# GpSimd paced by semaphores instead of buffer clears, and the b2 term in two rounds, in a two-pass mixture-of-experts and attention kernel

**Profile.** How to read it: one execution, slowest core, us unless ns; L and a number is a source line. 1 busy time by engine, 2 the same in 40 slices (tenths; PEclk the granted TensorE clock), 3 DMA queues, 4 the chain that set the end, 5 groups by cost and what they waited for, 6 DMA issues and landing times.

```text
span 777.1 us, 12990 instructions
## 1 busy us (share of the span) xinstructions
PE 519.2 (67%) x3164; PEld 445.3 (57%) x3165; DVE 443.4 (57%) x1272; ACT 350.2 (45%) x760; POOL 564.4 (73%) x683
## 2 busy tenths in 40 slices
PE   4368943999899996684335863499997999910000
PEld 3253333999799995363232653399997999810000
DVE  6989030555557777486874878155563667732222
ACT  3453411666566664685215743156663666610000
POOL 3388877777527777888888888777770677777765
PEclk9999985999999999795566955699998999965555
DMA  7993113566546674111111111256654666542221
GB/s 263 437 391 129 44 47 110 184 208 195 178 149 202 201 200 130 48 46 42 41 51 42 48 45 41 80 169 201 208 174 128 186 199 203 162 142 65 67 61 51
DMA packets 54165, 108.14 MB, mean 139 GB/s; under 512 B 12561, under 2 KB 19953, under 8 KB 53233
## 3 DMA queue, kind: packets, MB, share of 16 engines
q1 hardware_dynamic: 37744, 74.13, 28.1%
q0 software_dynamic: 16384, 33.59, 15.1%
HBM read 51.00 MB, written 56.62 MB: 138 GB/s over the span
## 4 chain that ended last, share of the span: by engine, by line
PE 42%; POOL 34%; issue 9%; DMA 6%; SPq 6%; DVE 1%; ACT 1%; POOLq 0%; DVEq 0%; ACTq 0%
PE PS L1154 19%; POOL YG L495 16%; POOL xs L472 14%; PE PS L1055 10%; PE PS L1164 10%; POOL spread L446 4%; PE PS L1256 3%; SPq L334 2%; DMA b<-b_p 2%; DMA xrow<-xs 1%; DMA xs<-U,row 1%; DMA YG<-ys,row 1%; PE PS L1257 1%; SPq L324 1%; PE PS L1242 1%
## 5 line engine op out<-in xcount | busy, mean ns | idle before, releaser
L495 POOL DMA_INDIRECT YG<-ys,row x256 | 250.8, 980 | 113.5 <-issue 70.5
L472 POOL DMA_INDIRECT xs<-U,row x256 | 258.9, 1011 | 91.5 <-issue 83.1
L1154 PE MATMUL PS<-W,xT 128*128 x768 | 186.9, 387 | 0.0
L854 DVE TENSOR_SCALAR glulin<-PS 128x512 f32<-128x512 f32 x96 | 66.4, 692 | 152.1 <-PE PS L1164 107.6
L1154 PEld LDWEIGHTS PS<-W,xT 128*128 128x128 f32 x768 | 141.5, 194 | 17.1 <-issue 1.0
L561 ACT ACTIVATE yrow<-PS 128x512 f32<-128x512 f32 x96 | 57.5, 598 | 112.6 <-PE PS L1164 112.6
L1164 PEld LDWEIGHTS PS<-W,hidT 128*128 128x128 f32 x768 | 100.5, 192 | 11.3 <-issue 6.5
L1164 PE MATMUL PS<-W,hidT 128*128 x768 | 102.0, 276 | 4.8 <-ACT hidT L569 4.8
L900 DVE SCALAR_TENSOR_TENSOR X<-YG,wtop,X 128x128 f32<-128x128 f32 x160 | 43.6, 346 | 78.9 <-DMA YG<-ys,row 78.9
L1055 PE MATMUL PS<-ident,xrow 128*128 128x128 f32 x384 | 59.8, 281 | 42.3 <-DMA xrow<-xs 42.3
L867 DVE SCALAR_TENSOR_TENSOR hid<-glulin,swish 128x512 f32<-128x512 f32 x96 | 66.5, 693 | 15.6 <-ACT swish L565 14.8
(11 more groups left out here) (162 smaller groups left out, 682.0 us busy)
## 6 DMA issues: line engine op xcount, KB each, us to landing
xrow<-xs SPq DMA_DIRECT2D x96, 256.0 KB
ys<-yrow SPq DMA_DIRECT2D x96, 256.0 KB, 2.1
xs<-YG SPq DMA_DIRECT2D x6, 2048.0 KB, 15.0
W<-in_w12T SPq DMA_DIRECT2D x1, 6144.0 KB, 32.3
xs<-U,row POOLq DMA_INDIRECT x256
YG<-ys,row POOLq DMA_INDIRECT x256
out<-X SPq DMA_DIRECT2D x8, 256.0 KB, 2.6
X<-in_x SPq DMA_DIRECT2D x4, 256.0 KB, 3.8
```

Of the source, the lines that this page charges most:

```text
L472: pool.indirect_dma_start(out=xs[c], out_offset=bass.IndirectOffsetOnAxis(ap=row[:, i:i + 1], axis=0), in_=U[:, (c * CT + t) * H:(c * CT + ...
L495: pool.indirect_dma_start(out=YG[:, t * TOPK + k, :], out_offset=None, in_=ys[c], in_offset=bass.IndirectOffsetOnAxis(ap=row[:, i:i + 1], ...
L854: v.tensor_scalar(glu[:, s, :].rearrange("p (q f) -> p q f", q=GT), h1[:, 0], LIMIT, None, ALU.min).then_inc(glu_ready, 1)
L1154: last = te.matmul(h1, xT[:, s, q * P:(q + 1) * P], W[:, bass.ds(es[q], 2 * H)], start=True, stop=True)
```

**Old kernel.**

| | us |
|---|---|
| median of 3 runs | 779.44 |
| lowest to highest | 779.4 to 781.62 |
| the profiled execution's own time | 778.84 |
| its span in the profile | 777.1 |
| busy: PE, PEld | 519.2, 445.3 |
| busy: DVE (VectorE) | 443.4 |
| busy: ACT (ScalarE) | 350.2 |
| busy: POOL (GpSimd) | 564.4 |

**Task.**

```python
def ffn(x):                                  # x: layernorm of the residual stream
    t = x * rsqrt(mean(x * x, -1) + EPS) * norm_scale
    g = t @ gate_w.T + gate_b                # 32 logits for each token
    vals, idx = top_k(g, 4)
    w = softmax(vals, -1)
    combine = zeros((T, 32)).at[arange(T)[:, None], idx].add(w)
    h1 = einsum('th,efh->tef', t, w1) + b1
    h = swiglu(h1)                           # min/clip at 7, sigmoid(1.702 glu), lin + 1
    out = einsum('tef,ehf->th', h * combine[:, :, None], w2) + combine @ b2
    return x + out

x = x + 0.5 * ffn(layernorm(x))
x = x + attention(layernorm(x))              # q, k: softmax over 128 after two projections
x = x + 0.5 * ffn(layernorm(x))
```

**Patch.** The clears are taken out. GpSimd waits instead, ahead of chosen transfers, for semaphores that the other engines raise as they go: in scatter 0 for routing of chunk 1 (`mask_ready`), the preparation of `W` (`w_ready`) and b2 (`keep_to_front`), in gather 1 and scatter 2 for attention and routing of the chunk beside them (`keep_to_attention`). `add_b2` handles 16 tiles in one piece, in two pieces for each expert layer, with its operand in buffers of the experts. That of the second layer moves behind the second `experts`, for both chunks, between the combine of phase 2 and that of phase 3.

```diff
--- before.py
+++ after.py
@@ -166,7 +166,6 @@
         base = sb("base", [P, NE])
         where = sb("where", [P, CT * NE])
         pos = sb("pos", [P, PAIRS], I32)
-        spread = sb("spread", [P, 256])
         pos_a = sb("pos_a", [P, PAIRS], I32)
         pos_b = sb("pos_b", [P, PAIRS], I32)
         row = sb("row", [P, NCHUNK * PAIRS], I32)
@@ -184,6 +183,8 @@
         vext = sb("vext", [P, 2, 2, H + 2])
         qT = hidT[:, 1].rearrange("p (s n) -> p s n", s=2)
         kvd = sb("kvd", [P, 2, KVW])
+        weightsT = [[glulin[:, 0].rearrange("p s n -> p (s n)"), glulin[:, 1].rearrange("p s n -> p (s n)")],
+                    [xT[:].rearrange("p s n -> p (s n)"), hidT[:].rearrange("p s n -> p (s n)")]]
         drec = sb("drec", [P, 2, NHEAD])
         ctxs = sb("ctxs", [P, 2, H])
 
@@ -212,7 +213,6 @@
         zero_ready = sem("zero_ready")
         filled = [sem(f"filled{c}") for c in range(NCHUNK)]
         const_step = sem("const_step")
-        rested = sem("rested")
         chain = sem("chain")
         stats_done = [sem(f"stats_done{c}") for c in range(NCHUNK)]
         var_ready = sem("var_ready")
@@ -372,7 +372,7 @@
             for c in range(NCHUNK):
                 for g in range(NCG):
 
-                    sp.wait_ge(b2_added, NCHUNK * NRG + c * NRG + (g + 1) * CG // GT)
+                    sp.wait_ge(b2_added, NCHUNK + c + 1)
                     sp.wait_ge(combined, PAIRS * (NCHUNK + c) + CG * TOPK * (g + 1))
                     t = c * CT + g * CG
                     sp.dma_start(out_v[c * NCG + g], X[:, t * H:(t + CG) * H].rearrange("p (t h) -> p t h", h=H))\
@@ -438,22 +438,33 @@
                 elif k > 1:
                     pool.wait_ge(multiplied, f * (NGF + 2) + k - 1)
 
-            rests = [0]
-
-            def rest():
-                wait_count(pool, rested, rests[0])
-                rests[0] += 1
-                g.memset(spread[:], 0.0).then_inc(rested, 1)
-
-            def keep_even(phase, i):
-
-                first, stop = {0: (8, 48), 3: (0, 54), 2: (0, 52)}[phase]
-                if first <= i < stop:
-                    rest()
-                elif i == stop and phase == 0:
-                    pool.wait_ge(b2_added, NCHUNK * NRG)
-                elif i == stop:
-                    pool.wait_ge(counted, NCHUNK + (1 if phase == 3 else 2))
+            def keep_to_front(i):
+
+                if 20 <= i < 32 and (i - 20) % 3 == 0:
+                    pool.wait_ge(mask_ready, NRG + (i - 20) // 3 + 1)
+                elif 36 <= i < 36 + NE // 2:
+                    pool.wait_ge(w_ready, i - 35)
+                elif i == 54:
+                    pool.wait_ge(b2_copied, 2)
+                elif i == 58:
+                    pool.wait_ge(b2_done, 1)
+                elif i == 61:
+                    pool.wait_ge(b2_added, 1)
+
+            def keep_to_attention(c, i):
+
+                ph = NCHUNK + c
+                k, part = divmod((i - 9 - 2 * c) * 355 // 100, 10)
+                if 0 <= k <= NB + 1 and part < 4:
+                    pool.wait_ge(qkv_turned, c * (NB + 2) + k + 1)
+                elif 2 <= k <= NB + 2:
+                    pool.wait_ge(ctx_kv_done, c * (NB + 1) + k - 1)
+                elif i == 47 or i == 49:
+                    pool.wait_ge(logits_done, ph * NRG + (i - 45) // 2)
+                elif 53 <= i < 53 + 2 * NRG and i % 2:
+                    pool.wait_ge(mask_ready, ph * NRG + (i - 51) // 2)
+                elif i == 61:
+                    pool.wait_ge(counted, ph + 1)
 
             def scatter(ph):
                 c = ph % NCHUNK
@@ -468,13 +479,15 @@
                     for k in range(TOPK):
                         if c:
                             keep_to_experts(ph // NCHUNK, 0, t * TOPK + k)
+                        elif ph:
+                            keep_to_attention(1, t * TOPK + k)
+                        else:
+                            keep_to_front(t * TOPK + k)
                         i = c * PAIRS + t * TOPK + k
                         pool.indirect_dma_start(
                             out=xs[c], out_offset=bass.IndirectOffsetOnAxis(ap=row[:, i:i + 1], axis=0),
                             in_=U[:, (c * CT + t) * H:(c * CT + t + 1) * H], in_offset=None,
                         ).then_inc(scattered[c], 16)
-                        if c == 0:
-                            keep_even(ph, t * TOPK + k)
 
             def gather(ph):
                 c = ph % NCHUNK
@@ -491,13 +504,13 @@
                     for k in range(TOPK):
                         if c == 0:
                             keep_to_experts(ph // NCHUNK, 1, t * TOPK + k)
+                        elif ph == 1:
+                            keep_to_attention(0, t * TOPK + k)
                         i = c * PAIRS + t * TOPK + k
                         pool.indirect_dma_start(
                             out=YG[:, t * TOPK + k, :], out_offset=None,
                             in_=ys[c], in_offset=bass.IndirectOffsetOnAxis(ap=row[:, i:i + 1], axis=0),
                         ).then_inc(gathered[t % 2], 16)
-                        if ph == 1:
-                            keep_even(NCHUNK + ph, t * TOPK + k)
 
             for f in range(2):
                 for c in range(NCHUNK):
@@ -621,19 +634,20 @@
 
             sweep(act, 0, NE // 2, 0, shifted_w1)
 
-            def add_b2(ph0, stop_ph):
-                for n in range(ph0 * NRG, stop_ph * NRG):
-                    act.wait_ge(b2_turned, n + 1)
-                    wait_count(act, b2_done, n - 1)
-                    a.activation(xT[:, n % 2, :], TP[n % 2], ACT.Copy).then_inc(b2_copied, 1)
-
-            add_b2(0, NCHUNK)
+            def add_b2(f):
+                for c in range(NCHUNK):
+                    act.wait_ge(b2_turned, f * NCHUNK + c + 1)
+                    for i in range(2):
+                        a.activation(weightsT[c][i], PS[:, 2 * i:2 * i + 2, :].rearrange("p b n -> p (b n)"), ACT.Copy)\
+                            .then_inc(b2_copied, 1)
+
+            add_b2(0)
             experts(0)
             for c in range(NCHUNK):
                 attention(c, NCHUNK + 2 * c)
                 route(NCHUNK + c, NCHUNK + 2 * c + 1)
-                add_b2(NCHUNK + c, NCHUNK + c + 1)
             experts(1)
+            add_b2(1)
 
 
         @block.vector
@@ -871,7 +885,7 @@
                         adding.stats()
 
                 if f == 0:
-                    dve.wait_ge(b2_added, NCHUNK * NRG)
+                    dve.wait_ge(b2_added, NCHUNK)
                 dve.wait_ge(base_done, CT * (f * NCHUNK + 1))
                 for k in range(4):
                     step(k, k % 2)
@@ -887,7 +901,8 @@
             def combine(ph, first, stop):
 
                 c = ph % NCHUNK
-                dve.wait_ge(b2_added, (ph + 1) * NRG)
+                if ph != NCHUNK:
+                    dve.wait_ge(b2_added, ph // NCHUNK * NCHUNK + NCHUNK)
                 for t0 in range(first, stop, 2):
                     for r in range(2):
                         dve.wait_ge(gathered[r], 16 * TOPK * ((ph * CT + t0) // 2 + 1))
@@ -999,31 +1014,25 @@
             dve.wait_ge(fold_copied, 2)
             split(abias_f, abias_r, abias_p)
 
-            def add_b2(ph0, stop_ph):
-
-                first, stop = ph0 * NRG, stop_ph * NRG
-
-                def weigh(n):
-                    t = n % (NCHUNK * NRG) * GT * TOPK
-                    if n >= NRG:
-                        dve.wait_ge(b2_turned, n - NRG + 1)
-                    v.tensor_tensor(place[:, n % NRG * GW:(n % NRG + 1) * GW].rearrange("p (t e) -> p t e", e=NE),
-                                    chosen[:, t * NE:(t + GT * TOPK) * NE].rearrange("p (t e) -> p t e", e=NE),
-                                    wtop[:, t:t + GT * TOPK].rearrange("p (t o) -> p t o", o=1)
-                                    .broadcast_to([P, GT * TOPK, NE]), ALU.mult).then_inc(weighted, 1)
-
-                dve.wait_ge(base_done, CT * stop_ph)
-                weigh(first)
-                weigh(first + 1)
-                for n in range(first, stop):
-                    if n + 2 < stop:
-                        weigh(n + 2)
-                    dve.wait_ge(b2_done, n + 1)
-                    g = n % (NCHUNK * NRG)
-                    xt = X[:, g * GW:(g + 1) * GW]
-                    v.tensor_tensor(xt, xt, PS[:, 4 + n % 2, :], ALU.add).then_inc(b2_added, 1)
-
-            add_b2(0, NCHUNK)
+            def add_b2(f):
+
+                dve.wait_ge(base_done, CT * NCHUNK * (f + 1))
+                if f:
+                    dve.wait_ge(combined, PAIRS * (NCHUNK + 1))
+                for c in range(NCHUNK):
+                    if c:
+                        dve.wait_ge(b2_turned, f * NCHUNK + c)
+                    v.tensor_tensor(place[:].rearrange("p (t e) -> p t e", e=NE),
+                                    chosen[:, c * PAIRS * NE:(c + 1) * PAIRS * NE].rearrange("p (t e) -> p t e", e=NE),
```

(56 more changed lines are left out.)

**After the run.** Change in run time: -2.7%.

The changed kernel took 757.55 us (median of 4 runs, 756.02 to 760.09) against 779.42 us before (4 runs), a ratio of 0.9725 with a 95% interval of 0.9694 to 0.9757. The profiled execution took 756.98 us, its span is 755.3 us.

What follows compares the result with a forecast made beforehand. GpSimd's one-after-another row scatters and gathers were taken to set the pace; about 9 us in the front and 18 in the middle sum to 27 us, from 779.4 to 752 us, range 740 to 765.

Steps and rivals of the forecast that it cites:

- A clear costs 0.17 us on GpSimd's chain: Front and middle: removing 40 and 106 clears at 0.17 us each saves 6.8 and 18 us, all on the chain.
- The front gains 9 us, and b2 in larger pieces is about as long: Up to the last front scatter: 6.8 us of clears plus 2.1 us of b2 wait go; b2's length stays about equal.
- The 2.1 us wait for b2: Front: GpSimd's 2.1 us wait for all of b2 goes, since only three scatters now stand behind the first b2 add.
- The second b2 lands where VectorE idles 69.9 us, so nothing is charged: Beside the last gather: VectorE idles 69.9 us waiting for rows, so the second b2 was charged no time.
- The middle gains 2 to 3 us more from b2 leaving VectorE, and loses as much in late waits: Between routing and attention: b2 leaving VectorE brings progress earlier, 2 to 3 us gained, the same lost in late waits.
- The way to slower: about 60 waits, 0.5 us late each: New waits tie GpSimd to attention and routing: 30 us lost against 27 gained, giving 782 us; chance of slower 0.05.

**Why the prediction was right, and where its terms were off.**

The main cause of the gain is that GpSimd no longer makes its 146 clears of a buffer that nobody reads. Its row transfers set the pace up to the first expert stage (here the front) and between the two expert layers (the middle). With only the clears, and the three waits at their end, taken out of the kernel before, it took 756.57 us against 778.07, a ratio of 0.9746 (0.9700 to 0.9791), where the whole change gave 757.55 us and 0.9725 (0.9694 to 0.9757). The rest of the change nets nothing that can be measured beside that.

The prediction was 752 us, from 27 us of gain; 21.8 us came between the two profiles.

- *A clear costs 0.17 us on GpSimd's chain.* Right as the mean price, though it was read from unlike rows, a gather with a clear (1.44 us) against a scatter without one (1.27 us). Like against like the pitch changes by 0.19 us: from 1.44 to 1.25 us in the gathers, from 1.46 to 1.27 in the scatters. In the middle, with 106 clears, 18 us were forecast and 18.6 came; with the clears out alone it was 17.5 us, 0.17 each, since the transfers themselves took 1.9 us longer in sum there (131.44 us against 129.55).
- *The front gains 9 us, and b2 in larger pieces is about as long.* The front gained 5.0 us (start of the last scatter 123.78 to 118.82 us). The 2.1 us wait for b2 did go and the clears did go. b2 itself was about as long (its last add ended at 106.4 us against 105.8); what the step left out is what its larger pieces do to GpSimd. VectorE now weighs (choice of experts times weight) 16 tiles in one operation of 2.29 us with both operands in SBUF, and GpSimd's scatters beside the two weighings took 3.01 and 2.64 us where others take 0.96: 3.7 us given back. Beside the eight pieces before, of 0.69 us at most, the longest scatter took 1.10 us. With the weighing's first operand taken from PSUM, at the same length of 2.29 us, both took their usual time and the front was 3.7 us shorter again.
- *The second b2 lands where VectorE idles 69.9 us, so nothing is charged.* This step failed. The last gather grew by 3.8 us (82.4 to 86.2): gathers of 2.88 and 2.08 us beside the two weighings and of 1.80 beside the adds after them, instead of 0.94, are 1.9 + 1.1 + 0.9 us. The idle time was VectorE's; the end was set by GpSimd, and VectorE's weighing held GpSimd's transfers. With b2 as it was and the clears out the last gather took 82.6 us, as before; with the weighing's first operand taken from PSUM it took 84.2.
- *The middle gains 2 to 3 us more from b2 leaving VectorE, and loses as much in late waits.* No late waits: beside the new waits all but two transfers start 0.30 or 0.31 us after the last one, those two start late without the waits too, and with the new waits taken out the kernel took 757.86 us against 757.55. The gain from b2 is there: with the clears out but b2 still behind the second routing, TensorE came to the first group of the second experts at 480.14 us, with b2 gone from there at 477.60, and the last scatter started within 0.11 us of the same time in both. It is 2.5 us and pays for part of what b2 costs at the two ends.
- *The way to slower: about 60 waits, 0.5 us late each.* Not seen, as the run without them shows. The code has 93 of them, none with a delay that shows.

The b2 round by itself is no gain: with the clears kept and b2 in its new form the kernel took 780.33 us, a ratio of 1.0035 (1.0015 to 1.0055) to the kernel before. Its cost is the weighing: with the first operand from PSUM (which leaves the choice of experts out of the b2 term) the changed kernel took 751.18 us, ratio 0.9671 (0.9644 to 0.9699), close to the 752 us that were forecast without that cost; its front gained 9.0 us and its middle 18.8, where 9 and 18 had been forecast.

The Trainium skill, page "SBUF — State Buffer", section "Who interferes with whom", says that a VectorE instruction with two SBUF inputs contends with a GpSimd instruction that reads SBUF, and one with at most one SBUF input, outside certain faster modes, does not. The traces agree: 2.08 to 3.01 us beside the weighing from SBUF, 0.95 to 0.96 beside that from PSUM. The same section also infers that a two-operand `tensor_tensor` leaves the making of GpSimd's DMA descriptors alone; here an indirect transfer, which takes its row numbers from SBUF, was held up by it, and the measurement decides.

Taking the operand from PSUM changed its type too, from bf16 to float32. The type is not the reason: in the changed kernel a VectorE operation of 0.69 us on two float32 tensors in SBUF held the transfers beside it in the same way, up to 1.47 us, and 101 transfers beside operations as long that read one float32 tensor, from PSUM, took 0.94 to 0.96.

The trace of the kernel before held the sign: a scatter that began 0.97 us into a VectorE operation of 1.75 us with both operands in SBUF (`place` from `chosen` and `where`) took 1.61 us.

Left open: why, in a row of 16 short two-operand adds of the combine in the last gather, two transfers that begin beside the earlier adds take 0.95 and 0.97 us and the third takes 1.80, up to 0.82 us after the last add.

**What to carry to other kernels.**

An operation put on an engine's critical chain only to pace it costs what it adds to the pitch, here 0.17 to 0.19 us of the 0.33 us that each of the 146 clears was busy. See first what the kernel does without any pacing, since here waits in place of the clears did nothing either. Work moved beside idle time of one engine is free only if it leaves the engine that sets the end alone: beside GpSimd's indirect transfers, check each long VectorE operation for two operands in SBUF, and see whether short pieces do, as they did for b2 before. Read the single transfers in the timeline, not their mean: in the front the mean rose by a tenth, and it was two transfers that did it.

**What the runs showed of the hardware that was not expected.**

In the changed kernel a single VectorE operation of 0.67 us or more with both operands in SBUF held every indirect transfer that GpSimd started at least 0.05 us after it, until 0.81 to 1.00 us past the operation's own end. Beside the weighings of 2.29 us the transfers started 0.1 to 1.0 us after them and took 2.08 to 3.01 us in all; beside an operation of 0.69 us on two float32 tensors they took 1.47 us at most. An operation of 2.29 us with one operand in PSUM left them at 0.94 to 0.96 us. In the changed kernel 24 transfers took over 1.25 us, and each of them ended 0.81 to 1.00 us after a VectorE operation, or a row of them, with two tensors in SBUF.
